# One of the eight products of dtu with B of a channel tile is made on GpSimd instead of VectorE

## The diff under test

In every channel tile but the first, the product of unit 6 of the tile's eight moves to GpSimd. GpSimd first makes a copy of dtu for itself in SBUF (behind its product with C of unit 0), and the product with B behind that of unit 2. VectorE leaves this product out and, ahead of the scan of unit 6, waits for GpSimd's. A new buffer of 512 elements per partition, `dtu_pool`, lies where a bias was that is no longer needed; two semaphores are added.

```diff
+        dtu_pool = place("bo", T)
...
+        POOL_B, POOL_DTU_AT, POOL_B_AT = 6, 0, 2
+
+        def by_pool(u):
+            return u >= UN and u % UN == POOL_B
+
+        def products_of_dve(u):
+            return sum(not by_pool(v) for v in range(u + 1))
...
-                    dve.wait_ge(S["bx_done"], c * UN)
+                    dve.wait_ge(S["bx_done"], products_of_dve(c * UN - 1))
...
             def times_b(c, k):
 
                 u = c * UN + k
+                if by_pool(u):
+                    return
...
-                    dve.wait_ge(S["bx_done"], u + 1)
+                    if by_pool(u):
+                        dve.wait_ge(S["bx_pool"], c)
+                    else:
+                        dve.wait_ge(S["bx_done"], products_of_dve(u))
...
+            def own_dtu(c):
+                pool.wait_ge(S["x_biased"], TT)
+                pool.wait_ge(S["dt_done"], c + 1)
+                if c >= 2:
+                    pool.wait_ge(S["bx_pool"], c - 1)
+                pool.tensor_tensor(dtu_pool, dt[:, c % DTS, :], uy[:, c, :], ALU.mult).then_inc(S["dtu_pool"], 1)
+
+            def times_b(c):
+                u = c * UN + POOL_B
+                pool.wait_ge(S["reduced"], u - WR + 1)
+                pool.wait_ge(S["dtu_pool"], c)
+                two = dtu_pool.rearrange("p (a t) -> p a t", a=1).to_broadcast([P, NU, T])
+                pool.tensor_tensor(work[u % WR], two, b_bc[:, NU * POOL_B:NU * (POOL_B + 1), :], ALU.mult).then_inc(S["bx_pool"], 1)
...
+                    if c and k == POOL_DTU_AT:
+                        own_dtu(c)
+                    if c and k == POOL_B_AT:
+                        times_b(c)
```

More of the change, by code:

```diff
@@ L150, in build @@
             "wo_mm", "x1_done", "xh_done", "xhT_mm", "xmT_done", "in_mm", "conv_a", "conv_tap", "u_done",
-            "dA_zeroed", "a_ready", "bx_done", "scanned", "hc_done", "hc_last", "reduced", "y_raw", "y_done", "first_dt_mm", "first_dt_read", "dtu_done", "dt_abs", "sp_step", "dt_done",
+            "dA_zeroed", "a_ready", "bx_done", "dtu_pool", "bx_pool", "scanned", "hc_done", "hc_last", "reduced", "y_raw", "y_done", "first_dt_mm", "first_dt_read", "dtu_done", "dt_abs", "sp_step", "dt_done",
             "wk_hi", "wk_lo", "wq_hi", "wq_lo", "wv_hi", "wv_lo", "wo_hi", "wo_lo", "winx_hi", "winx_lo", "xnT_hi", "xnT_lo", "sT_hi", "sT_lo", "xmT_hi", "xmT_lo",
```

## What the kernel has to compute

```python
x_dbl = jnp.einsum('bsd,ed->bse', u, x_proj_w)           # u: 512 tokens x 1024 channels
dt_r, B, C = jnp.split(x_dbl, [DT_RANK, DT_RANK + N], axis=-1)   # N = 16 states
dt = jax.nn.softplus(jnp.einsum('bsr,dr->bsd', dt_r, dt_proj_w) + dt_proj_b)
A = -jnp.exp(A_log)

def step(h, inp):
    dt_t, B_t, C_t, u_t = inp
    dA = jnp.exp(dt_t[:, :, None] * A)
    h = h * dA + (dt_t * u_t)[:, :, None] * B_t[:, None, :]
    y = jnp.einsum('bdn,bn->bd', h, C_t)
    return (h, y)
...
y = jnp.transpose(ys, (1, 0, 2)) + u * D_param
y = y * jax.nn.silu(z)
return jnp.einsum('bsd,ed->bse', y, out_proj_w)
```

## Where the time went without the edit

| | us |
|---|---|
| median of 3 runs (lowest, highest) | 402.42 (400.68, 402.61) |
| the profiled execution's own time | 401.88 |
| its span on the slowest core (all cores 391.3 to 400.1) | 400.1 |
| VectorE busy | 355.1 (89%) |
| TensorE busy | 306.4 (77%) |
| GpSimd busy | 239.7 (60%) |
| ScalarE busy | 163.1 (41%) |

### Profiler output for the unedited kernel

One profiled execution on the slowest core, in us unless ns is written; L12 is line 12 of the kernel. 1 busy time (PEld: TensorE's weight loads), 2 busy tenths in 40 slices (PEclk: granted clock), 3 DMA queues, 4 the chain that ended last, 5 costly groups with the idle time before them and its releaser, 6 DMA issues.

```text
span 400.1 us, 2777 instructions; the slowest of 8 cores (391.3 to 400.1 us)
## 1 busy us (share of the span) xinstructions
PE 306.4 (77%) x880; PEld 161.1 (40%) x880; DVE 355.1 (89%) x349; ACT 163.1 (41%) x240; POOL 239.7 (60%) x136
## 2 busy tenths in 40 slices
PE   6689379575699997576986668978867969667786
PEld 5457268564577742122322223324323324222242
DVE  5788987879949949989999999999999999999942
ACT  1223033363034346524584536476466345233200
POOL 3661994529300002676787897888878967877710
PEclk9698959988969999987999999999998999998999
DMA  7999999970000009980000000000000000000002
GB/s 175 256 308 225 344 323 303 286 220 0 2 1 1 0 8 174 296 265 0 0 0 0 2 1 0 0 0 1 0 0 2 0 0 0 0 0 1 2 0 105
DMA packets 12126, 33.00 MB, mean 82 GB/s; under 512 B 1776, under 2 KB 1904, under 8 KB 12112
## 3 DMA queue, kind: packets, MB, share of 16 engines
q1 hardware_dynamic: 12112, 32.83, 28.5%
HBM read 31.71 MB, written 1.11 MB: 82 GB/s over the span
## 4 chain that ended last, share of the span: by engine, by line
DVE 39%; issue 22%; PE 20%; DMA 8%; ACT 4%; POOL 4%; SPq 3%; DVEq 0%; ACTq 0%; POOLq 0%
DVE arena L855 15%; DVE arena L811 13%; PE bankA L288 6%; DMA arena<-bc_d 5%; PE bankA L280 3%; DVE arena L633 3%; DMA arena<-in_wk 3%; SPq L257 2%; ACT bankA L589 2%; POOL wq_lo L899 2%; PE bankA L450 2%; PE bankB L387 2%; PE bankB L450 2%; DVE sT_lo L646 2%; POOL wk_lo L899 1%
## 5 line engine op out<-in xcount | busy, mean ns | idle before, releaser
L948 POOL TENSOR_TENSOR arena<-arena 128x1024 f32<-128x1024 f32 x63 | 150.9, 2395 | 93.8 <-DVE arena L855 90.5
L462 PE MATMUL bankB<-arena,ident 128*128 128x512 f32 x252 | 127.5, 643 | 56.8 <-POOL arena L948 47.9
L855 DVE TENSOR_TENSOR_SCAN arena<-bankA,arena 128x1024 f32<-128x1024 f32 x64 | 145.7, 2278 | 0.1
L589 ACT ACTIVATE bankA<-arena,neg_a 128x511 f32<-128x511 f32 x128 | 83.1, 681 | 108.0 <-DVE arena L855 107.7
L462 PEld LDWEIGHTS bankB<-arena,ident 128*128 128x128 f32 x252 | 46.7, 199 | 136.3 <-POOL arena L948 79.7
L811 DVE TENSOR_TENSOR arena<-bankB,arena 128x1024 f32<-128x1024 f32 x64 | 77.1, 1204 | 2.3 <-DMA arena<-bc_d 2.0
L633 DVE SCALAR_TENSOR_TENSOR arena<-arena 128x1024 f32<-128x1024 f32 x16 | 29.1, 1851 | 1.9 <-issue 1.9
L398 PE MATMUL bankB<-arena,w_inz 128*128 128x512 f32 x64 | 29.3, 600 | 0.9 <-ACT arena L546 0.9
L771 DVE SCALAR_TENSOR_TENSOR arena<-bankA,cols,arena 128x511 f32<-128x511 f32 (+2 forms) x24 | 17.9, 748 | 4.3 <-ACT arena L537 3.7
L888 POOL TENSOR_TENSOR rstd<-mv,minus_half 128x1 f32<-128x1 f32 x12 | 8.0, 666 | 19.8 <-DVE mv L622 19.8
L398 PEld LDWEIGHTS bankB<-arena,w_inz 128*128 128x128 f32 x64 | 12.3, 194 | 17.5 <-issue 15.9
(11 more groups left out here) (150 smaller groups left out, 457.1 us busy)
## 6 DMA issues: line engine op xcount, KB each, us to landing
arena<-bc_d SPq DMA_DIRECT2D x14, 512.0 KB, 14.7
arena<-in_w_emb SPq DMA_DIRECT2D x4, 1024.0 KB, 22.9
arena<-in_w_ada SPq DMA_DIRECT2D x4, 1024.0 KB, 26.2
w_inx<-in_w_inx SPq DMA_DIRECT2D x1, 2048.0 KB, 25.5
arena<-in_w_gate SPq DMA_DIRECT2D x1, 2048.0 KB, 25.6
w_inz<-in_w_inz SPq DMA_DIRECT2D x1, 2048.0 KB, 13.3
arena<-in_w_out SPq DMA_DIRECT2D x1, 2048.0 KB, 13.0
arena<-in_x SPq DMA_DIRECT2D x4, 256.0 KB, 4.3
```

Source lines behind the costliest of these rows:

```text
L462: mm = pe.matmul(ybank, ident[:, :], work[u % WR][:, n, :], start=(k == 0 and n == 0), stop=(u in (LAST - 1, c * UN + UN - 1) and n == NU ...
L589: e = act.activation(dA[u % len(dA)][:, n, 1:T], dt[:, c % DTS, 1:T], ACT.Exp, scale=neg_a[:, s:s + 1])
L855: dve.tensor_tensor_scan(w, dA[u % len(dA)].rearrange("p n t -> p (n t)"), w, 0.0, ALU.mult, ALU.add).then_inc(S["scanned"], 1)
L948: pool.tensor_tensor(work[u % WR], work[u % WR], c_bc[:, NU * k:NU * (k + 1), :], ALU.mult).then_inc(S["hc_done"], 1)
```

## Expected

The prediction took VectorE to bound the scan stage; seven removed products save 7.6 us with nothing added there, so 402.4 - 7.6 = 394.8 us. It predicted 394.9 us, range 393.3 to 397.6.

## Measured

The changed kernel takes 404.34 us (median of 10 runs, 403.57 to 408.02) beside 401.04 us of the kernel before (10 runs, 400.21 to 404.62).

What follows compares the result with a forecast made beforehand.

Steps and rivals of the forecast that it cites:

- VectorE bounds the scan stage: Scan stage: scans idle only 0.1 us, products with B 2.3 us, so each instruction leaving VectorE shortens it.
- Each tile loses 1.09 us, 7.6 us in all: VectorE, seven tiles: each removed product saves 1.12 - 0.03 = 1.09 us, 7.6 us together.
- GpSimd has room for 25.7 us, falls up to about 2.5 us behind the scans, has caught up by unit 7, and its product is ready in time: GpSimd, scan stage: 3.67 us more per tile fits 42.4 us idle, 9.1 remain; product ready some 5 us early.
- Nothing is added on VectorE: VectorE, scan stage: the change gives it no extra work, so no time was set against the 7.6 us saved.
- The way to the other side that was named: GpSimd products stretch to about 2.7 us, 29.4 us a tile against VectorE's 28.5: 409 us; slower by over 0.5%: 0.04.

Runs made afterwards that it cites:

- fold and gate behind: Changed kernel with GpSimd's fold of w_out (tiles 1 to 6) and gate of y (tiles 2 to 6) moved behind unit 7: 402.22 us, ratio 0.9992.

## Review

### Why the prediction was wrong

The main cause: VectorE's dtu = dt x u, which reads two inputs from SBUF, had to wait for GpSimd's instructions, because after the change GpSimd was busy when VectorE came to it. On the mean of all cores one dtu went from 0.67 to 2.29 us, 7 x 1.62 = 11.3 us a core, more than the 7.9 us that the removed products gave. With one of the two inputs read from PSUM in place of u, and nothing else changed, each dtu took 0.67 us, the scan stage (first scan to the last two, mean of eight cores) went from 223.3 to 213.1 us, and the kernel took 391.7 us, 2.6% less than before the change.

Both halves of the change were needed for the size of it. With the product only left out of VectorE, the seven dtu cost 2.0 us more than before; with the added work only given to GpSimd, 3.9 us; with both, 11.3 us.

The Trainium skill has this, in the page "SBUF — State Buffer", section "Who interferes with whom": a VectorE instruction with two SBUF inputs contends with a GpSimd instruction that reads SBUF, and one with at most one SBUF input, outside the two-port modes, does not. The traces agree: 4.97 us and 0.67 us, both begun a quarter of a microsecond into a GpSimd product. The Trainium skill also says, in the same page, section "Summary: rules for kernel authors", that the second to issue blocks until the first finishes. The lengths of the dtu agree with that in most cases. Over the four kernels in which dtu was held up (the changed one, the product left out, GpSimd's extra alone, fold and gate behind), 152 of them began inside a product of GpSimd, which takes 2.35 us. However far into it they began, 121 of them ended 2.9 us after its start. The other 31 ended 5.2 us after it: they let the next GpSimd product go first too, though it began after them, and there the measurement decides. In the kernel before, GpSimd came second, with 0.51 us of the dtu still to run, and its product took 2.71 us in place of 2.35, 0.36 us more.

Point by point:

- "VectorE bounds the scan stage": right. In the tiles 1 to 7 it was idle for 0.2 us in every one of the kernels, and their length followed the dtu and the removed products to 0.1 us.
- "Each tile loses 1.09 us, 7.6 us in all": right in kind and size. From dtu to dtu in tiles without an output block is 292.56 - 264.67 = 27.89 us before, and 258.38 - 231.62 = 26.76 us with the dtu out of the conflict, 1.13 us, or 7.9 us for seven tiles (195.4 - 187.5 us on the mean of eight cores). The forecast was a little low, in part because it halved 4.46 us, the time from the start of one scan to the end of the next, and so took 2.23 us for a scan with no product behind it; in the changed kernel such a scan takes 2.20 us from start to start, as one with a product does. Of the 7.9 us, 0.8 were lost again in tile 0, where VectorE was idle for 1.9 us in the kernel with the dtu out of the conflict, in place of 1.1; the whole stage was 7.1 us shorter.
- "GpSimd has room for 25.7 us, falls up to about 2.5 us behind the scans, has caught up by unit 7, and its product is ready in time": right as a schedule, with the delay a little short. The product was ready 5.1 to 6.5 us before its scan, the idle time of scans stayed 0.1 us, and GpSimd had caught up by unit 7; but it fell up to 3.0 us behind, at unit 5.
- "Nothing is added on VectorE": this is the step that failed. The term was put at nothing and measured 11.3 us. The delay of GpSimd was looked at only for what waits for it by a semaphore. VectorE comes to the dtu behind the scan of unit 6, 0.2 to 1.7 us after GpSimd has begun the product with C of unit 5, with that of unit 6 still before it. The wait for that has no semaphore, and the row of the dtu was not among those read.
- The removal itself did part of the harm, which no step looked for. It takes 1.1 us out between the scans of units 4 and 5, so VectorE reaches the dtu 1.1 us sooner. With the product left out and GpSimd given nothing, three of seven dtu already lasted 1.33 us.
- The way to the other side that was named, GpSimd's products stretching to 2.7 us and GpSimd becoming the limit (409 us), did not happen: they took 2.39 us on the mean. Its sum also set 29.4 us against 28.5 us a tile for VectorE, where the tiles of the kernel before took 28.2 us on the mean (27.9 to 29.1). The contention was there, but the engine held up was VectorE, in one small instruction per tile. GpSimd's product of 2.71 us behind each dtu in the trace before had the sign of it.

The sum with the missing term, over the eight-core means of the tiles 1 to 7: 195.4 - 7.9 + 11.3 = 198.8 us, measured 198.8. The kernel pays by its slowest core, and the holdups differ from core to core. Before the change the stage took 219.1 to 221.6 us on the eight cores; after it, 219.0 to 228.3. The forecast of the time also stood on 402.4 us for the kernel before, which took 401.0 over ten runs; that made the miss 1.4 us smaller than the step alone would have.

### What to carry to other kernels

Before work is moved to GpSimd, list the VectorE instructions with two inputs in SBUF and look at what GpSimd is doing when each begins; idle time on GpSimd in total says nothing of that moment. One short instruction of this kind per round cost up to nearly two whole GpSimd instructions here (4.97 us in place of 0.67). What helped was one of its inputs in PSUM, and the dtu lost nothing where GpSimd was idle when it began. Reordering GpSimd's own work helped less: with two of its operations moved behind the last unit of a tile, one dtu still took 1.57 us and the kernel 402.2 us. A held instruction counts as busy: compare the mean time of each group before and after, the small groups too.

### What the runs showed of the hardware that was not expected

When GpSimd has a second product waiting, VectorE gets in between the two or it does not, and the offset at its start does not say which. In channel tile 3 of the changed kernel the slowest core's dtu began 0.24 us into a GpSimd product and lasted 4.97 us. This is core 2 in the same tile, VectorE, then GpSimd:

```profile
231.57 2.65 DVE L806 TENSOR_TENSOR bankB<-arena 128x512 f32<-128x512 f32 x1
```

```profile
231.32 5.10 POOL L975 TENSOR_TENSOR arena<-arena 128x1024 f32<-128x1024 f32 x2
```

The dtu began 0.25 us into the first product, as there, yet it ran between the two and ended at 234.22, and the second product took 2.80 us, the first 2.34. The difference, 4.97 - 2.65 = 2.32 us, is about one GpSimd product. Three cores had the short case in this tile, five the long one, with offsets of 0.24 to 0.26 us and of 0.22 to 0.26 us. What decides it was not tried.

The holdups went with a lower clock of TensorE. Its granted clock over the whole execution was 0.938 before (mean of eight cores), 0.915 in the changed kernel and 0.942 with one input of the dtu in PSUM. On the changed kernel's slowest core TensorE had less to do after the long dtu at 229.58 us, 4.54 of 9.00 us, and its granted clock fell. Stretches of that core, with PE's busy time first and its clock behind the last engine:

```profile
229.00:236.00 7.00, 6.20 (x13) 1.84 (x11) 6.97 (x4) 1.30 (x2) 4.99 (x3) 1.00 0.00 1
236.00:245.00 9.00, 4.54 (x8) 1.96 (x8) 9.00 (x6) 4.12 (x7) 5.96 (x4) 0.81 0.00 0
...
295.00:305.00 10.00, 5.54 (x7) 2.19 (x7) 10.00 (x7) 4.73 (x8) 6.57 (x4) 0.70 0.01 2
...
386.00:402.40 16.40, 13.23 (x29) 5.46 (x27) 3.30 (x5) 0.00 (x0) 0.00 (x0) 0.91 0.17 64
```

Before, the clock of the slowest core was 1.00 from 210 to 265 us, 0.98 from 265 to 310, and 1.00 in the last 15 us. Within the stage this is off the path: the tiles 1 to 7 add up without it. At the end it is on it: from the start of the last two scans to the end the slowest core took 402.4 - 377.8 = 24.6 us, before 400.1 - 376.4 = 23.7. In the changed kernel the cores 4 to 7, with a granted clock of 0.91 to 0.95 in the last 16.4 us, took 23.9 to 24.6 us for this, and the cores 0 to 3, with 0.99 to 1.00, took 23.7 to 23.8. But the kernel before, with 1.00 on every core, took 23.6 to 26.0 us. So that the 0.9 us come from the clock is not shown.
